# Reordered batches, split value products and relocated shared-FFN buffers in a cross-attention and MoE kernel

## The edit

The batch order is laid out anew on three engines; the value products of the first half of the heads are made in two parts; the last batch is taken out of the loop function and its scores are interleaved with the first two groups' router steps; router steps run two groups ahead; the shared weights are loaded in two halves behind the keys of two batches, and the last rows are cleared behind them; each stack's queries are loaded ahead of its keys; FFN buffers (`eg`, `xe`, `xfT`, the router's small tiles) lie elsewhere in SBUF and the group's transposes and down products alternate banks. The diff, cut to its core:

```diff
@@ SBUF
-        eg = sb("eg", [P, E, KC, FF], scope=s2)
-        xe = sb("xe", [S, B, XROW], scope=s2)
         s3 = ExitStack()
         xf = [xf0, sb("xf1", [S, GB, D], scope=s3)]
+        xfT = [sb(f"xfT{p}", [P, 2, KC, GT], F32R, scope=s3) for p in range(2)]
...
+        gap = sb("gap", [P, 480], scope=s2)
+        xe = sb("xe", [S, B, XROW], scope=s2)
+        eg = sb("eg", [P, E, KC, FF], scope=s2)
@@ sync
             def load_keys(b, p, hh):
-                need(sp, sc_done, 6 * b - 12 + 3 * hh + 3)
                 sp.wait_ge(k_out[hh], 16 * b + 16)
...
             def load_stack(b, p, hh):
+                sp.wait_ge(sc_done, 6 * b - 12 + 3 * hh + 3)
+                load_queries(b, p, hh)
                 load_keys(b, p, hh)
-                load_queries(b, p, hh)
...
+            batch(B - 4, 0)
+            for dst, w in ((rw_raw, router_w), (sg_raw, sh_gate)):
+                weight(dst[:, :, :], w).then_inc(sh_in, 16)
+            batch(B - 3, 1)
+            for dst, w in ((su_raw, sh_up), (sd, sh_down)):
+                weight(dst[:, :, :], w).then_inc(sh_in, 16)
             clear_rows(CLEARED * (B // 2 - 2), TILES - CLEARED * (B // 2 - 2))
-            for dst, w in ((sg_raw, sh_gate), (su_raw, sh_up), (sd, sh_down), (rw_raw, router_w)):
-                weight(dst[:, :, :], w).then_inc(sh_in, 16)
-            for b in range(B - 4, B):
-                batch(b, b % 2)
@@ tensor, batch
                 scores(b, p, 1, 0)
                 maxima(8, 9)
+                if not first:
+                    output(b - 1, 2 * b + 2)
+                maxima(10, 11)
+
+                scores(b, p, 1, 1)
+                if nxt:
+                    project_v(b + 1, 1 - p, (2,), keys + 1)
+                maxima(12, 13)
                 if nxt:
                     turn_max(b + 1, 1 - p, 0)
-                    project_v(b + 1, 1 - p, (2,), keys + 1)
-
-                scores(b, p, 1, 1)
-                maxima(10, 11)
-                if not first:
-                    output(b - 1, 2 * b + 3 if nxt else 2 * B)
-                maxima(12, 13)
                 if exists(b + 3):
                     turn_ctx(b + 3, 1 - p, i + 1 + p, 0)
+                values(b, p, 0, (0,))
 
                 scores(b, p, 1, 2)
                 maxima(14, 15)
                 if exists(b + 3):
                     turn_ctx(b + 3, 1 - p, i + 1 + p, 1)
-                values(b, p, 0)
+                values(b, p, 0, (1,))
@@ tensor, groups and last batch
+            def group(g):
+
+                ahead = g + 2 < G
+                gate_up(g, 0)
+                if g == 0:
+                    pe.wait_ge(turned_ok, B)
+                if g == 2:
+                    ranks()
+                for f in range(1, FC):
                     gate_up(g, f)
-                    if f in router_steps:
-                        router_steps[f](g + 1)
-                if g == G - 2:
-                    ranks()
+                    if g == 0 and f == 1:
+                        output(B - 1, 2 * B)
+                if ahead:
+                    turn_xf(g + 2)
                 down(g, 0)
+                if ahead:
+                    router_logits(g + 2)
                 down(g, 1)
-
-            pe.wait_ge(exp_ok, 6 * B)
-            pe.wait_ge(red, H * B)
-            turn_xf(0)
-            pe.wait_ge(sh_in, 64)
-            pe.wait_ge(sw_lo, 3)
-            router_logits(0)
-            output(B - 1, 2 * B)
-            turn_logits(0)
...
+                if ahead:
+                    turn_logits(g + 2)
+
+            last = B - 1
+            scores(last, 1, 0, 0)
+            turn_max(last, 1, 1)
+            values(last - 1, 0, 1)
...
+            turn_xf(0)
+            scores(last, 1, 0, 1)
+            scores(last, 1, 0, 2)
+            pe.wait_ge(red, H * B)
+            pe.wait_ge(sw_lo, 1)
+            router_logits(0)
+            scores(last, 1, 1, 0)
+            output(last - 1, 2 * B)
+            turn_logits(0)
+            scores(last, 1, 1, 1)
+            turn_xf(1)
+            scores(last, 1, 1, 2)
+            values(last, 1, 0)
+            router_logits(1)
+            values(last, 1, 1)
+            turn_logits(1)
+            pe.wait_ge(sw_lo, 3)
@@ vector, batch
                 if nxt:
-                    maxima(b + 1, (0, 1))
+                    maxima(b + 1, (0, 1, 2, 3))
                 if not first:
                     turn_out(b - 1)
-                if nxt:
-                    maxima(b + 1, (2, 3))
...
+                    maxima(b + 1, (4, 5, 6, 7))
...
                     split_max(b + 1, 0)
                     maxima(b + 1, (8, 9))
-                    put_values(b + 1, 1 - p)
-                    maxima(b + 1, (10, 11))
                 if not first:
...
                     add_attention(b - 1)
                 if nxt:
+                    maxima(b + 1, (10, 11))
+                    put_values(b + 1, 1 - p)
@@ vector, group 2
+            hidden(2, 0)
+            rows_to_route(3)
+            tiles_by_expert()
+            hidden(2, 1)
+            running_tiles()
+            hidden(2, 2)
+            places()
+            hidden(2, 3)
@@ scalar, batch
                 exps(b, 0, 2)
-                if exists(b + 2):
-                    second_part(b + 2, 1)
                 if nxt:
                     put_values(b + 1, 1 - p)
                 exps(b, 1, 0)
+                if exists(b + 2):
+                    second_part(b + 2, 1)
+                exps(b, 1, 1)
                 if nxt:
                     put_max(b + 1, 1 - p, 0)
-                exps(b, 1, 1)
```

More of the change, by code:

```diff
@@ L165, in build @@
         s2 = ExitStack()
-        eg = sb("eg", [P, E, KC, FF], scope=s2)
-        xe = sb("xe", [S, B, XROW], scope=s2)
         s3 = ExitStack()
         xf = [xf0, sb("xf1", [S, GB, D], scope=s3)]
+        xfT = [sb(f"xfT{p}", [P, 2, KC, GT], F32R, scope=s3) for p in range(2)]
+        rw_hi = sb("rw_hi", [P, KC, E], F32R, scope=s3)
+        sg_hi = sb("sg_hi", [P, KC, FF], F32R, scope=s3)
+        su_hi = sb("su_hi", [P, KC, FF], F32R, scope=s3)
+        sg, su, rw = (sg_hi, sg_lo), (su_hi, su_lo), (rw_hi, rw_lo)
+        silu = [sb(f"silu{p}", [P, GT], scope=s3) for p in range(2)]
+        hT = sb("hT", [P, FC, GT], scope=s3)
+        lgT = sb("lgT", [E, GT], scope=s3)
         passed = sb("passed", [P, TILES * E], scope=s3)
@@ L172, in build @@
         rank = sb("rank", [S, B, E], scope=s3)
[L173 to L180, removed]
+        lg = sb("lg", [S, GB, E], scope=s3)
+        top = sb("top", [S, GB], scope=s3)
+        score = sb("score", [S, 2, GB], scope=s3)
+        eq = sb("eq", [S, GB, E], scope=s3)
+        pick = sb("pick", [S, GB], scope=s3)
+        hot = sb("hot", [S, B, E], scope=s3)
+        tot = sb("tot", [P, E], scope=s3)
+        ntile = sb("ntile", [P, E], scope=s3)
+        upto = sb("upto", [P, E], scope=s3)
+        first_row = sb("first_row", [P, E], scope=s3)
         s3.close()
@@ L305, in build, with xf_banks, down_banks @@
         block = stack.enter_context(nc.Block())
-        def g_lead(g):
-            return 0 if g + 2 == G else 1
+        def xf_banks(g):
+            return (b4, b5) if g < 2 else (b0, b1)
+        def down_banks(g):
+            return (b7, b0) if g < 2 else (b0, b7)
         def exists(b):
@@ L458, in _, with store_rows @@
             out_rows = resid_dram.rearrange("(b s) d -> s b d", s=S)
-            for g in range(G):
+            def store_rows(g):
                 sp.wait_ge(y_ok, 2 * g + 2)
@@ L467, in load_rows @@
                 sp.dma_start(xs[p][:, :], xs_dram[bass.ds(t * P, P), :]).then_inc(xs_in[p], 16)
+            for g in range(G - 1):
+                store_rows(g)
             sp.wait_ge(scat, 16 * B)
@@ L471, in _ @@
                 load_rows(p, p)
+            store_rows(G - 1)
             with sp.Fori(1, TILES // SLOTS) as i:
@@ L596, in turn_max @@
                 need(pe, mt_ok, 2 * b + hh)
-                need(pe, x2_ok, b - 2 + hh)
+                need(pe, x2_ok, b - 1)
                 for h in range(HH):
@@ L615, in scores, with values @@
                 mm.then_inc(sc_done, 1)
-            def values(b, p, hh):
+            def values(b, p, hh, halves=(0, 1)):
                 pe.wait_ge(exp_ok, 6 * b + 3 * hh + 3)
@@ L625, in values @@
                     need(pe, turned_ok, b)
-                for g in range(2):
+                for g in halves:
                     for c, (_, n) in enumerate(KEY_CHUNKS):
@@ L632, in values @@
                                                   pT[hh][0:n, c, h * S:(h + 1) * S], start=(c == 0), stop=(c == 2))
-                mm.then_inc(pv_done, 1)
+                if 1 in halves:
+                    mm.then_inc(pv_done, 1)
             def output(b, turns):
@@ L720, in _ @@
                 batch(2 * i + 1, 1, i)
-            for b in range(B - 4, B):
+            for b in range(B - 4, B - 1):
                 batch(b, b % 2, b // 2)
-            values(B - 1, 1, 1)
```

(206 more changed lines are left out.)

22 lines of the change are left out of this document (6 added, 16 removed).

## The program it belongs to

```python
x = x + tanh(g_xattn) * attention(layernorm(x), ctx_1024, ctx_1024)   # 16 heads of 16, softmax
normed = layernorm(x) again, in the FFN: xf = norm(layernorm(x)) * ln_w + ln_b
logits = xf @ router_w                    # 8 experts
top_idx, top_score = argmax(logits), sigmoid(max(logits))
xe = xf * top_score, for the chosen expert alone
routed = (silu(xe @ gate_w[e]) * (xe @ up_w[e])) @ down_w[e]
shared = (silu(xf @ sh_gate) * (xf @ sh_up)) @ sh_down
x = x + tanh(g_ffn) * (layernorm(x) + routed + shared)
```

## Where the time went without the edit

| what | value |
|---|---|
| median of 3 runs | 551.07 us (543.82 to 554.05) |
| the profiled execution's own time | 547.12 us |
| its span in the trace | 545.4 us |
| TensorE (PE) busy | 481.0 us (88%) |
| VectorE (DVE) busy | 380.6 us (70%) |
| ScalarE (ACT) busy | 267.6 us (49%) |
| GpSimd (POOL) busy | 164.5 us (30%) |
| mean granted TensorE clock | 0.962 |

### Its profile

The page is one execution under the profiler, slowest core; times in us unless marked ns, Lnnn a source line. Parts: engine busy times, 40 slices in busy tenths (PEclk is TensorE's granted clock), DMA queues, the critical chain, the costliest instruction groups (busy, mean ns, idle before and its releaser), DMA issues. The chain is left out here.

```text
span 545.4 us, 13428 instructions
## 1 busy us (share of the span) xinstructions
PE 481.0 (88%) x4548; PEld 390.5 (72%) x4549; DVE 380.6 (70%) x859; ACT 267.6 (49%) x409; POOL 164.5 (30%) x169
## 2 busy tenths in 40 slices
PE   5675789999999999999959877899996899999993
PEld 5442577877778877788838655788885688888882
DVE  6893578777787887887846756877553578777761
ACT  3341556665566655666625542311212466666650
POOL 7350201111011110111101441452355144544542
PEclk9999599999999999999989987999999799999998
DMA  8969587698886989978983900720134112212200
GB/s 225 217 185 235 192 168 174 136 218 169 184 211 164 217 178 196 200 171 216 236 192 81 288 22 1 276 66 2 34 94 120 49 48 79 62 57 83 68 21 0
DMA packets 79459, 75.42 MB, mean 138 GB/s; under 512 B 31083, under 2 KB 70336, under 8 KB 79426
## 3 DMA queue, kind: packets, MB, share of 16 engines
q1 hardware_dynamic: 76642, 69.46, 53.0%
q0 software_dynamic: 2784, 5.52, 3.2%
HBM read 52.53 MB, written 23.91 MB: 140 GB/s over the span
## 5 line engine op out<-in xcount | busy, mean ns | idle before, releaser
L1268 DVE TENSOR_REDUCE negmax<-single 112x1 f32<-112x375 f32 x256 | 126.7, 536 | 15.9 <-PE single L590 14.3
L995 ACT ACTIVATE pT<-pair 128x896 f32<-128x896 f32 (+1 forms) x96 | 88.0, 916 | 38.5 <-PE pair L613 38.5
L590 PE MATMUL single<-kst,qst 96*112 96x375 bf16 x256 | 71.3, 346 | 24.7 <-DVE negmax L1268 11.1
L1711 POOL TENSOR_TENSOR scaled<-turned,rec 128x448 f32<-128x448 f32 x16 | 15.1, 942 | 179.2 <-DVE rec L1286 179.2
L613 PE MATMUL pair<-qst,kst 98*128 98x112 bf16 x768 | 55.9, 217 | 5.2 <-ACT pT L995 3.1
L590 PEld LDWEIGHTS single<-kst,qst 96*112 96x112 bf16 x256 | 28.5, 131 | 43.7 <-DVE negmax L1268 21.8
L613 PEld LDWEIGHTS pair<-qst,kst 98*128 98x128 bf16 x768 | 42.2, 100 | 15.8 <-issue 9.4
L509 PE MATMUL single<-ctxT,wkT 128*128 128x376 f32 x192 | 44.5, 372 | 2.9 <-ACT ctxT L901 1.7
L631 PE MATMUL single<-pT,vst 128*17 128x112 f32 (+1 forms) x1536 | 46.6, 264 | 0.0
L1764 POOL DMA_INDIRECT out<-resid,who x21 | 30.3, 1445 | 47.9 <-DVE resid L1576 45.7
L521 PE MATMUL single<-wvT,ctxT 128*128 128x256 f32 (+1 forms) x288 | 42.8, 293 | 0.0
(11 more groups left out here) (176 smaller groups left out, 919.4 us busy)
## 6 DMA issues: line engine op xcount, KB each, us to landing
k_parts_dram<-kp SPq DMA_DIRECT2D x32, 281.2 KB, 3.5
kst<-k_parts_dram SPq DMA_DIRECT2D x32, 281.2 KB, 4.3
kst<-k_parts_dram SPq DMA_DIRECT2D x32, 187.5 KB, 4.7
qst<-q_parts_dram SPq DMA_DIRECT2D x30, 168.0 KB, 5.4
cin<-in_ctx SPq DMA_DIRECT2D x16, 256.0 KB
eu<-in_L_ffn_up_w SPq DMA_DIRECT2D x8, 512.0 KB, 6.4
ed<-in_L_ffn_down_w SPq DMA_DIRECT2D x8, 512.0 KB, 7.5
eg<-in_L_ffn_gate_w SPq DMA_DIRECT2D x8, 512.0 KB, 6.9
```

The source lines that it names most:

```text
L590: nc.tensor.matmul((b2, b3)[h % 2][0:S, 0:NK], qst[p][0:ROWS, h * S:(h + 1) * S], kst[p][0:ROWS, h * NK:(h + 1) * NK], start=True, stop=Tr ...
L995: nc.scalar.activation(pT[hh][0:n, c, :].rearrange("p (a n) -> p a n", a=2), pair[0:n, :].rearrange("p (a n) -> p a n", a=2)[:, :, 0:4 * S ...
L1268: nc.vector.tensor_reduce(negmax[:, h:h + 1], (b2, b3)[h % 2][0:S, 0:NK], AX.X, ALU.max, negate=True).then_inc(red, 1)
```

## A guess before measuring

TensorE was taken to bound the batch loop, with matmuls filling 16.05 of 16.50 us of a batch. The gains, 2 + 8 + 6 + 4 = 20 us from 551, gave 531 us, range 521 to 543 us.

## On the chip

The kernel now needs 8.8% more time.

The changed kernel took 594.76 us (median of 4 runs, 592.72 to 596.39) against 548.19 us before (543.82 to 554.05): ratio 1.0877, 95% interval 1.0792 to 1.0963, 8.8% slower. The span of the profiled run went from 545.4 to 591.0 us.

A forecast was written before the change was run, and what follows sets the result against it.

The forecast's parts named there:

- The new order inside a batch: Batch loop: rearranging can give back only the 0.45 us left of a batch, about 2 us for the whole loop.
- The other side: Batch loop: some 14 batches each wait 1.5 us more, costing 21 us, ending near 552 us; chance 0.18 within 2%.
- Shared weights and clearing moved behind the keys: One batch near the loop's end, 24.50 us in place of 16.50: the whole 8 us comes back.
- The router's steps put between the last scores: Stretch around the last batch: idle 7.3 us shrinks to 2 and the clock recovers somewhat, 6 us gained.
- The ranks made earlier: After the shared FFN: ranks come some 7 us earlier, so about 4 us of the 5.31 us wait goes.

## Afterwards

### Why the prediction was wrong

The main cause of the slowdown is that each batch's first-half keys were loaded too late, because their load stood in SyncE's one queue behind a store that the change had delayed. In the changed kernel TensorE waited for keys in 14 batches, 2.2 to 4.7 us each and 3.3 us in the mean; with nothing altered but that store, moved behind the load, the kernel took 530.22 us in place of 594.76.

- **The step that failed: "The new order inside a batch can give back only the 0.45 us left, so I count about 2 us for the loop as a whole."** It took TensorE's 16.05 busy of 16.50 us as the bound of the loop and did not follow what feeds TensorE, though two of the moves that delay the keys, the queries loaded ahead of them and ScalarE's later part, stand in the diff. Busy time says how little there is to win; how little there is to lose stands in the slack of what feeds the engine. In one batch before, the first store of keys was issued at 169.59 and the last piece of its load at about 173.6; such pieces landed a median 4.7 us later, and TensorE used the keys at 179.38: some 1.1 us of slack, an estimate from these rows. The queries, which came behind the keys, had next to none: TensorE waited 0.2 to 0.6 us for them in five batches. The change put 2.4 us into the way ahead of the load (5.50 against 3.06 us after the first store), and the median landing of the last keys went from 5.0 to 6.5 us over the loop; with the queries alone put back behind the keys it was 5.3, so most of that is the 168 KB of queries now ahead. Together 3.9 us against 1.1 of slack leaves 2.8, near the 3.3 us waited. The loop cost 49.50 us over 11 batches where a gain of 2 was counted.
- **The other side**, a rearranged loop that waits 1.5 us more a batch on maxima, keys or divided products and ends near 552 us, was argued from transfers at a DMA share of 0.92. Keys was the right place, the size was a third (4.5 us a batch), and the ground did not hold: 0.92 was one batch, ten batches before had 0.84, and the slow loop had 0.66. Of the 3.9 us more on the keys' way, 2.4 are a later issue and 1.5 a slower landing. With TensorE's new order and the divided products kept and the keys' way mended, the kernel took 529.70 us, so these cost nothing that shows.
- **Who caused the delay.** With ScalarE's second key part put back alone the kernel took 570.67 us, with keys again ahead of queries alone 572.63, with both 544.33, with VectorE's maxima in pairs as well 529.70; the maxima in pairs alone took 594.28. The gains of 24, 22 and 0 us do not add to 65, because VectorE's rest and ScalarE's part follow one another and only the later sets the store.
- **The wait cost more than itself.** Of the 4.5 us a batch some 3.3 are the wait. The rest is slower work behind it: in a batch of 20.70 us with a wait of 3.20, TensorE was busy for 17.50 us at a mean granted clock of 0.92, where a batch before took 16.05 at 1.00. The 42 value products that follow the wait took 2.06 us, before 1.32, so part of them ran at the lower of the clock's two levels, 1.2 in place of 2.4 GHz.
- **Shared weights and clearing moved behind the keys**, which was to give "the whole 8 us back" in the one long batch: right in mechanism. The changed kernel got 5.35 us of it back, the loop's own wait remaining; with the late store alone moved, that batch took 16.30 us in place of 24.50, 8.2 us.
- **The router's steps put between the last scores, 6 us**: 4.16 us measured in the stretch up to the first gate product. The interleaving worked; the term was mis-sized by 1.8 us. The two batches ahead of that stretch took 34.49 us in place of 31.85, and still 34.35 with the late store moved; with all three moves on ScalarE, VectorE and SyncE undone they took 32.20, so that loss goes with those moves and not with the interleaving.
- **The ranks made earlier, 4 us of the wait for sorted rows**: that wait did fall from 5.31 to 0.57 us, but the stretch from first gate product to first expert tile went from 82.12 to 81.79 only. All idle time of TensorE in it fell from 6.66 to 4.45 us and its busy time rose from 75.36 to 77.33, at a mean granted clock of 0.96 in place of 0.99; the stretch also took in the last batch's output products (1.97 us) and gave up the router's steps of one group. The largest wait is new, 3.46 us: VectorE's scaling of the second group's four row blocks took 6.33 us, where every group's took 1.14 before, and TensorE waited for the hidden product behind it. That scaling takes 6.33 to 6.35 us in all seven kernels with the change. The lines of VectorE (the first group's scaling and this one), GpSimd and TensorE in the changed kernel's timelines:

```profile
387.29 1.14 DVE L1476 TENSOR_SCALAR xe<-xf,score 112x256 f32<-112x256 f32 x4
...
396.39 6.33 DVE L1476 TENSOR_SCALAR xe<-xf,score 112x256 f32<-112x256 f32 x4
```

```profile
396.35 2.39 POOL L1773 TENSOR_TENSOR xf<-xf,lnb 112x1024 f32<-112x1024 f32 x1 [4.25 <-DVE xf L1423]
398.71 1.17 POOL L1778 TENSOR_SCALAR xn<-xn,tanhs 112x1024 f32<-112x1024 f32 x1
399.97 2.34 POOL L1782 TENSOR_TENSOR xall<-xall,xn 112x1024 f32<-112x1024 f32 x1
```

```profile
403.30 1.86 PE L768 MATMUL single<-xfT,su_hi 128*128 128x448 f32 x4 [3.46 <-DVE hT L1485]
```

The scaling in the changed kernel stretches over just the time in which GpSimd runs its three instructions (before, GpSimd had ended the same three at 347.09 when a scaling began at 348.06), and behind the 3.46 us of idle TensorE takes 1.86 us for products that take 0.97 elsewhere. No run moved GpSimd's work away, so this part is argued from the rows. The Trainium skill's page "SBUF — State Buffer", section "Who interferes with whom", says that VectorE and GpSimd share one pair of ports as an exclusive lock, and that a `tensor_scalar` in its two-port modes can be blocked by GpSimd for a whole instruction; the trace agrees, with 6.33 us against 1.14.

With the keys on time, by the late store's move alone, the kernel takes 530 us, 2.9% less than before. By the spans of the traces that is 16.6 us: 8.2 in the long batch, 4.1 in the eleven batches, 2.0 from there to the first gate product, 1.2 in the FFN and 2.0 in the expert tiles, less 0.8 at the start. So a good part of the forecast gain was there, and one queue's order hid it.

### What to carry to other kernels

Before an order is changed on any engine, follow what feeds the busiest one, from the instruction that makes the data through the store and the load to the wait, and note the slack of each step; a bound read from busy share says nothing of it. In a queue that is served in order, a store that waits for one half of the data must not stand ahead of loads that need only the other half; one moved line was worth 64.5 us here. Where two engines work one behind the other, undo them together as well as alone: VectorE's order measured as free alone and was worth 14.6 us once ScalarE's part and the keys' loads were put back.

### What the runs showed of the hardware that was not expected

- A wait in SyncE's program holds every later DMA issue of that queue. The queue's waits for the third key parts at its stores sum to 94.1 us before, 166.1 us in the changed kernel and 31.4 us with the store moved; in the last it waits 71.9 us for stores to land, and TensorE waits only 2.4 us for keys. The Trainium skill's page "DMA: Bandwidth & Descriptors", section "Two DMAs through the same engine are not ordered", asks that the issuing engine wait for a store's semaphore before a load of the same bytes; this kernel does so, and the runs show that where the wait stands decides what else it holds up.
- A wait of some 3 us for keys in each batch also lowered TensorE's granted clock, batch after batch: five batches of the changed kernel ran at a mean of 0.85 to 0.92, where batches before ran at 1.00.
